# Linear-attention denominators from key sums multiplied into Q, and a rotation accumulated in place

**Trace summary.** One profiled execution on the slowest core, in us unless ns is written; L12 is line 12 of the kernel. 1 busy time (PEld: TensorE's weight loads), 2 busy tenths in 40 slices (PEclk: granted clock), 3 DMA queues, 4 the chain that ended last, 5 costly groups with the idle time before them and its releaser, 6 DMA issues.

```text
span 2617.6 us, 33276 instructions; the slowest of 8 cores (2603.5 to 2617.6 us)
## 1 busy us (share of the span) xinstructions
PE 2537.1 (97%) x12182; PEld 1166.1 (45%) x12182; DVE 1080.4 (41%) x1401; ACT 1159.4 (44%) x1319; POOL 74.9 (3%) x115
## 2 busy tenths in 40 slices
PE   5999999999989999999999999999999999999998
PEld 3444444444434444444444444444444444444443
DVE  6458887567654344444423333333331111111111
ACT  4546677755545432233336666666661111111111
POOL 1000000000000000000000000000000000000000
PEclk9999999999989999999999999999999999999999
DMA  7668777576645556455545444444543211222210
GB/s 259 210 197 243 215 246 225 197 230 235 225 160 221 225 182 236 184 208 224 202 159 177 163 172 172 175 173 159 185 161 137 109 53 73 109 109 93 109 65 33
DMA packets 79823, 452.14 MB, mean 173 GB/s; under 512 B 8880, under 2 KB 9008, under 8 KB 43952
## 3 DMA queue, kind: packets, MB, share of 16 engines
q1 hardware_dynamic: 63936, 359.82, 39.9%
q0 software_dynamic: 15728, 90.18, 9.6%
HBM read 393.35 MB, written 56.62 MB: 172 GB/s over the span
## 4 chain that ended last, share of the span: by engine, by line
PE 90%; DMA 3%; DVE 2%; ACT 2%; issue 1%; SPq 0%; ACTq 0%; DVEq 0%; POOLq 0%; POOL 0%
PE psa L697 23%; PE psb L697 22%; PE psb L703 12%; PE psa L703 12%; PE psa L521 9%; PE psa L607 4%; PE psb L607 2%; PE psa L506 2%; DMA arena<-w1s 1%; PE psb L486 1%; DVE arena L979 1%; DMA arena<-x 1%; PE psa L528 1%; ACT arena L757 1%; PE psa L529 1%
## 5 line engine op out<-in xcount | busy, mean ns | idle before, releaser
L697 PE MATMUL psa<-arena 128*128 128x512 bf16 x2880 | 632.5, 380 | 0.0
L697 PE MATMUL psb<-arena 128*128 128x512 bf16 x2752 | 601.5, 379 | 0.0
L697 PEld LDWEIGHTS psa<-arena 128*128 128x128 bf16 x2880 | 282.8, 98 | 342.0 <-issue 4.8
L697 PEld LDWEIGHTS psb<-arena 128*128 128x128 bf16 x2752 | 269.2, 98 | 324.3
L1133 DVE TENSOR_TENSOR arena<-arena 128x2048 bf16<-128x2048 bf16 (+1 forms) x129 | 204.9, 1588 | 424.7 <-ACT arena L877 424.5
L979 DVE BATCH_NORM_STATS2 arena<-arena 128x6 f32<-128x512 f32 x256 | 164.6, 681 | 503.0 <-ACT arena L936 473.4
L874 ACT ACTIVATE arena<-arena 128x2048 bf16<-128x2048 f32 (+1 forms) x132 | 263.3, 1995 | 107.0 <-PE psb L697 49.6
L521 PE MATMUL psa<-arena 128*128 128x512 bf16 x1280 | 308.2, 379 | 0.0
L703 PE MATMUL psa<-arena 128*128 128x512 fp8e4 x1408 | 305.2, 379 | 0.0
L703 PE MATMUL psb<-arena 128*128 128x512 fp8e4 x1408 | 305.2, 379 | 0.0
L906 ACT ACTIVATE arena<-psa 128x512 f32<-128x512 f32 x156 | 92.8, 597 | 470.5 <-DVE arena L1141 264.7
(11 more groups left out here) (104 smaller groups left out, 1615.2 us busy)
## 6 DMA issues: line engine op xcount, KB each, us to landing
arena<-w3s SPq DMA_DIRECT2D x88, 1024.0 KB, 5.0
arena<-w2s SPq DMA_DIRECT2D x60, 1024.0 KB, 7.0
arena<-w1s SPq DMA_DIRECT2D x88, 512.0 KB, 5.2
arena<-w1s SPq DMA_DIRECT2D x44, 1024.0 KB, 5.2
arena<-x POOLq DMA_DIRECT2D x32, 1024.0 KB, 7.1
arena<-w2s SPq DMA_DIRECT2D x56, 512.0 KB, 5.4
hids<-arena POOLq DMA_DIRECT2D x44, 512.0 KB, 6.9
arena<-wqk SPq DMA_DIRECT2D x40, 512.0 KB, 4.8
```

What stands on the lines that cost most here:

```text
L697: mm = pe.matmul(bank(unit_bank(s, tb)), qst[p % 3][:, 128 * d:128 * d + 128], q_all[:, d, 512 * tb:512 * tb + 512], start=(d == 0), stop= ...
```

**Timings so far.**

| | before |
|---|---|
| median of 3 runs | 2622.2 us (2619.76 to 2622.54) |
| the profiled execution's own time | 2619.19 us |
| its span, slowest of 8 cores | 2617.6 us (others from 2603.5) |
| TensorE busy, of the span | 2537.1 us (97%) |
| VectorE busy | 1080.4 us (41%) |
| ScalarE busy | 1159.4 us (44%) |
| TensorE waits, 0 to 620 us: transposes of x (L486) for VectorE's norm (L992) | 35.0 us, 4 times, longest 29.5 |
| the rotation (L528) for VectorE's elu (L1020) | 11.6 us, 9 times, longest 2.8 |
| the numerator (L557) for VectorE's output product (L1037) | 2.7 us, 4 times |

**Reference program.**

```python
q = q * cos + _rotate_half(q) * sin
k = k * cos + _rotate_half(k) * sin
qf = jax.nn.elu(q) + 1.0
kf = jax.nn.elu(k) + 1.0
def step(carry, inp):
    state, z = carry
    q_s, k_s, v_s = inp
    state = state + k_s[..., :, None] * v_s[..., None, :]
    z = z + k_s
    num = jnp.einsum('bhe,bhed->bhd', q_s, state)
    den = jnp.einsum('bhe,bhe->bh', q_s, z)[..., None] + EPS
    return ((state, z), num / den)
...
x = x + _layernorm(_L0_attn_ref(_layernorm(x, axis=-1), ...))
x = x + _layernorm(_L0_ffn_ref(_layernorm(x, axis=-1), ...))
```

**Patch.** The product with cosines is made in place in the PSUM bank of the unit's own sums, and the permutation's product is added to it there; the units rotate through three banks (1, 2, 0). The state's right half now holds, per chunk, the running sums of keys: the product of the chunk's keys with `mask` gives the sums up to each token, VectorE copies them, multiplies them into Q, and one product with `ones` gives the denominators; `below` (the strict lower triangle) later completes the sums for the next chunk. Of the weight pieces, strip units lose their sum on VectorE, units before 13 get a second piece, and the Wo stage gets 50 places for pieces instead of 40. The first tile is normalised before the second one's statistics, x tiles 1 to 3 are requested earlier among the wv pieces, and the order at the end of the units and one threshold's place are changed.

```diff
-                gamma(("u", r), "D")
-            elif r < 16:
-                gamma(("u", r), "AD"[r % 2] )
...
-            gamma(("b", i), "ADA" if i % 2 == 0 else "AD")
+            gamma(("b", i), "ADAD" if i < 2 else "ADA")
...
-                    pool.wait_ge(r_act, (4, 6, 7)[i - 1])
+                    pool.wait_ge(r_act, (2, 4, 6)[i - 1])
...
-                    mm = pe.matmul(bank(r % 2), w[:, 128 * d:128 * d + 128], xn_all[:, tb, d],
-                                   start=(d == 0), stop=(d == 15))
+                    mm = pe.matmul(bank(PB[r % 3]), w[:, 128 * d:128 * d + 128], xn_all[:, tb, d],
+                                   start=(d == 0), stop=False, skip_group_check=True)
...
             def rot(r):
                 pe.wait_ge(a_cs, r + 1)
-                after(pe, a_fin, r)
-                pe.matmul(bank(2), ident, qc, start=True, stop=False)
-                pe.matmul(bank(2), perm, qs, start=False, stop=True).then_inc(a_rot, 1)
+                pe.matmul(bank(PB[r % 3]), perm, qs, start=False, stop=True,
+                          skip_group_check=True).then_inc(a_rot, 1)
...
+            def update(j):
+                g, i = j // 16, j % 16
                 if i == 15:
                     return
+                pe.wait_ge(t_st, j + 1)
+                pe.matmul(bank(6, 0, 128), kt_of(j), v_all[:, i, 128 * g:128 * g + 128],
+                          start=False, stop=False, skip_group_check=True)
+                pe.matmul(bank(6, 128, 128), kt_of(j), below,
+                          start=False, stop=False, skip_group_check=True)
+
+            def key_sums(j):
                 pe.wait_ge(t_ke, j // 4 + 1)
+                after(pe, t_st, j)
+                pe.matmul(bank(6, 128, 128), kt_of(j), mask,
+                          start=(j % 16 == 0), stop=False, skip_group_check=True).then_inc(t_sc, 1)
+
+            def state(j):
                 if j > 0:
-                    pe.wait_ge(t_st, upd_count(j - 1))
-                kt = ktok[(j // 4) % 2][:, 128 * (i % 4):128 * (i % 4) + 128]
-                pe.matmul(bank(6, 0, 128), kt, v_all[:, i, 128 * g:128 * g + 128],
-                          start=(i == 0), stop=False, skip_group_check=True)
-                pe.matmul(bank(6, 128, 128), kt, ones,
-                          start=False, stop=False, skip_group_check=True).then_inc(t_sc, 1)
+                    update(j - 1)
+                key_sums(j)
...
                 after(pe, t_x, j)
-                mm = pe.matmul(bank(5), ones, sm[j % 2], start=True, stop=(i == 0))
-                if i > 0:
-                    mm = pe.matmul(bank(5), st[(j - 1) % 2][:, 128:256], qchunk(g, i),
-                                   start=False, stop=True)
-                mm.then_inc(t_nd, 1)
+                pe.wait_ge(t_qz, j + 1)
+                pe.matmul(bank(5), ones, qz, start=True, stop=True).then_inc(t_nd, 1)
...
-                if r < 2:
-                    pe.wait_ge(a_v, 15 + r)
-                else:
-                    pe.wait_ge(a_qb, r - 1)
+                if r in (0, 2):
+                    pe.wait_ge(a_v, 15 + r // 2)
+                after(pe, a_fin, r - 2)
...
             stat1(0)
-            for i in range(NT):
+            norm1(0)
+            stat1(1)
+            for i in range(1, NT):
...
+                dve.tensor_tensor(bank(PB[r % 3]), bank(PB[r % 3]), cos_t[:, 512 * tb:512 * tb + 512], OP.mult)
                 after(dve, a_rot, r)
-                dve.tensor_tensor(qc, qb[r % 2], cos_t[:, 512 * tb:512 * tb + 512], OP.mult)
...
             def state_copy(j):
-                if j % 16 == 15:
-                    return
-                dve.wait_ge(t_sc, upd_count(j))
+                c0 = 128 if j % 16 == 0 else 0
+                dve.wait_ge(t_sc, j + 1)
+                dve.tensor_copy(st[j % 2][:, c0:256], bank(6, c0, 256 - c0)).then_inc(t_st, 1)
+
+            def weighted_q(j):
+                dve.wait_ge(t_st, j + 1)
                 after(dve, t_nd, j)
-                dve.tensor_copy(st[j % 2], bank(6, 0, 256)).then_inc(t_st, 1)
+                dve.tensor_tensor(hv(qz), qchunk(j // 16, j % 16),
+                                  st[j % 2][:, None, 128:256].to_broadcast([128, 4, 128]),
+                                  OP.mult).then_inc(t_qz, 1)
```

More of the change, by code:

```diff
@@ L26 @@
 NW2A = 28
-ARENA_F32 = 52984
+ARENA_F32 = 53048
 Q0 = 0
@@ L126, in q_unit @@
     return 4 + 4 * ((r - 16) // 16) + r % 4, (r // 4) % 4
-def upd_count(j):
-    return 15 * (j // 16) + min(j % 16 + 1, 15)
 SEQ = ([2 * h for h in range(NA)] + [2 * h + 1 for h in range(NA)] + list(range(2 * NA, 2 * NHC)))
@@ L156 @@
 G2_AT = {p: [NW2A + 2 * p, NW2A + 2 * p + 1] for p in range(NG2 // 2)}
-G3_AT = {p: [k for k in range(3 * (p - 10) // 2, 3 * (p - 9) // 2) if k < NHC] for p in range(10, 40)}
+G3_AT = {p: [k for k in range(3 * (p - 8) // 2, 3 * (p - 7) // 2) if k < NHC] for p in range(8, 40)}
 P_G2, P_G3 = 9, 40
@@ L209, in build_nc @@
     sind = ext("sind", [128, S], BF16)
-    cst = ext("cst", [128, 512], BF16)
+    cst = ext("cst", [128, 640], BF16)
     y = nc.dram_tensor("y", [S, D], F32, kind="ExternalOutput").ap()
@@ L256, in build_nc @@
         qb = [b16(TMP + 3072 + 1024 * n, 512) for n in range(2)]
-        qc, qs = b16(TMP + 5120, 512), b16(TMP + 6144, 512)
+        qz, qs = b16(TMP + 5120, 512), b16(TMP + 6144, 512)
         ex = b16(TMP + 7168, 512)
@@ L260, in build_nc @@
         rc = f32(TMP + 10240, 512)
-        cst_t = b16(FIX, 512)
+        cst_t = b16(FIX, 640)
         ident, perm = b16(FIX, 128), b16(FIX + 256, 128)
[L263 to L267, removed]
+        ones, mask, below = b16(FIX + 512, 128), b16(FIX + 768, 128), b16(FIX + 1024, 128)
+        gcol = f32(FIX + 1280, 220)
+        onesf = f32(FIX + 2160, 128)
+        stats = [f32(FIX + 2672 + 96 * n, 24) for n in range(2)]
+        col = f32(FIX + 2864, 64)
         mv = [col[:, 2 * n:2 * n + 2] for n in range(2)]
@@ L319, in build_nc @@
         t_o, t_sc, t_st = sem("t_o"), sem("t_sc"), sem("t_st")
-        t_kt, t_ke = sem("t_kt"), sem("t_ke")
+        t_kt, t_ke, t_qz = sem("t_kt"), sem("t_ke"), sem("t_qz")
         xr_ld = [sem(f"xr_ld{n}") for n in range(2)]
@@ L344, in build_nc @@
         BR = [0, 1, 2, 7, 3, 4]
+        PB = [1, 2, 0]
         def parts(t):
@@ L505, in v_unit @@
                 for d in range(16):
-                    mm = pe.matmul(bank(i % 2), xn_all[:, i // 4, d, 128 * (i % 4):128 * (i % 4) + 128],
+                    mm = pe.matmul(bank((i + 1) % 2), xn_all[:, i // 4, d, 128 * (i % 4):128 * (i % 4) + 128],
                                    wvb[:, 512 * d:512 * d + 512], start=(d == 0), stop=(d == 15))
@@ L536, in scores, with kt_of @@
                           start=True, stop=True).then_inc(t_s, 1)
-            def state(j):
+            def kt_of(j):
+                return ktok[(j // 4) % 2][:, 128 * (j % 4):128 * (j % 4) + 128]
+            def update(j):
                 g, i = j // 16, j % 16
@@ L559, in num_den @@
                 if i > 0:
-                    pe.matmul(bank(4), st[(j - 1) % 2][:, 0:128], qchunk(g, i), start=False, stop=True)
+                    pe.wait_ge(t_st, j + 1)
+                    pe.matmul(bank(4), st[j % 2][:, 0:128], qchunk(g, i), start=False, stop=True)
                 after(pe, t_x, j)
-                mm = pe.matmul(bank(5), ones, sm[j % 2], start=True, stop=(i == 0))
-                if i > 0:
-                    mm = pe.matmul(bank(5), st[(j - 1) % 2][:, 128:256], qchunk(g, i),
-                                   start=False, stop=True)
-                mm.then_inc(t_nd, 1)
+                pe.wait_ge(t_qz, j + 1)
+                pe.matmul(bank(5), ones, qz, start=True, stop=True).then_inc(t_nd, 1)
             def k_tokens(b):
@@ L608, in wo_mm @@
                                  wo_t[:, oc, 512 * b:512 * b + 512], start=(oc == 0), stop=(oc == 15))
-            rot(NU - 1)
-            oc_next = 0
+            oc_at = [[0, 1], [2, 3], [4, 5, 6], [7, 8, 9], [10, 11], [12, 13], [14, 15]]
             for n in range(7):
@@ L618, in _ @@
                 if n == 0:
-                    pe.wait_ge(a_qb, NU)
+                    pe.wait_ge(a_fin, NU - 2)
                     pe.wait_ge(t_ke, 16)
-                    pe.wait_ge(t_o, 49)
                 if n == 1:
+                    pe.wait_ge(a_fin, NU - 1)
+                    for oc in range(2):
+                        wo_mm(0, oc, 1, 1)
+                if n == 2:
                     pe.wait_ge(a_fin, NU)
-                    for oc in range(2):
+                    for oc in range(4):
                         wo_mm(0, oc, 2, 2)
-                for oc in range(oc_next, oc_next + (4 if n == 6 else 2)):
+                for oc in oc_at[n]:
                     pe.wait_ge(r_act, PC.cast[("wo", 2 * oc + 1)])
-                    for b in ([0, 1, 3] if n == 0 else range(4)):
+                    for b in ([0, 3], [0, 1, 3])[n] if n < 2 else range(4):
```

(23 more changed lines are left out.)

**After the run.** Run time went down by 1.1%.

The changed kernel takes 2593.4 us (median of 4 runs, 2591.34 to 2595.93) beside 2621.72 us for the kernel before: a ratio of 0.9893, 95% interval 0.9876 to 0.9911, or 28 us less. The forecast said 2594 us, but the terms of its sum did not come out as written.

A forecast was written before the change was run, and what follows sets the result against it. The prediction took TensorE to bound the kernel where the change acts. It summed 2622 - 26 + 5 - 8 = 2593 us and predicted 2594 us, range 2582 to 2607 us.

The forecast's parts named there:

- About 26 us off TensorE, all on the path: Attention: 140 products of 512 columns removed at 0.215 us, 64 of 128 added at 0.06, about 26 us saved on TensorE.
- VectorE's unit of about 4.95 us: Attention unit: VectorE's work rises from 4.3 to about 4.95 us, while TensorE's unit falls to about 4.7 us.
- a give-back of 5 us: Some 34 units that also sum weights are bound by VectorE by 0.2 us; strip units catch up; 5 us lost.
- The two prices: VectorE's cosine product in float32 PSUM costs 0.69 us instead of 0.42; weighting Q adds a bfloat16 product of about 0.42.
- The rotation in place, counted as 80 products of TensorE: One 512-column product less on TensorE in each of the 80 rotations, at 0.215 us each, all on the path.
- 6 us gained: Between 160 and 200 us: TensorE's waits for a rotation's free bank shrink, with two weight pieces per unit and three banks.
- The FFN is untouched: The FFN stage: no change in time claimed.
- 2 us from the start and the tail: Start and tail: 2 us gained from the earlier first normalisation and the tail.

**Why the time was predicted right and the sum behind it wrong.**

The main cause of the 28 us is where the weight pieces lie, not the new arithmetic. The new places alone, in the kernel before, gave 2604.4 us, 18.5 us less than before; the whole change without them gave 2617.4 us, 5.5 us less. Together they give 2593.4 us, 28 us less. So the new arithmetic, the third bank and the new order bring 5.5 us alone and 11 us on top of the new places. That the forecast of 2594 us met the time is luck: its terms erred in both directions.

**"About 26 us off TensorE, all on the path": right in its size, wrong in where it lies.** 140 products of 512 columns less and 64 of 128 columns more did take 27 us from TensorE's busy time. But in attention VectorE took over the path in the units in which it also sums a piece of weights. There the stage from the rotation of unit 21 to that of unit 79 fell by 5.3 us, from 296.7 to 291.4, and 2.3 us of that the new places bring alone. With the old places it even rose, to 304.8 us.

**VectorE's unit of about 4.95 us and a give-back of 5 us: the step that failed.** The forecast took VectorE's busy share of the old unit, 4.3 us, added the dearer cosine product and the weighting of Q, and took the sum for the unit's length. The two prices were right (690 and 425 ns measured), though the terms 4.3, 0.27 and 0.42 make 5.0 and not 4.95. In the trace a unit with a sum of weights keeps VectorE busy for 4.90 us, but it lasts 5.18 us and 5.26 on average, where TensorE alone needs 4.70: 0.28 us of each go to operations that wait for the result of the one ahead, 0.17 us from the copy of the state to the weighting of Q and 0.10 us from the clip to elu. Nor did the units that cast a strip, which have no sum, make up for it: they ran at TensorE's 4.70 us, and TensorE met a late output product 38 times, 16.4 us in all. With VectorE's sums in the units cut to a quarter of their columns (409 instead of 1208 ns; the other weights of those pieces are left out) the changed kernel took 19.7 us less, 17.5 of it in attention; the kernel with the old arithmetic and the new places took the same time with short sums as with long (2604.9 beside 2604.4 us). So the give-back in attention was some 17 us, not 5.

**The rotation in place, counted as 80 products of TensorE, was worth nothing.** With the identity product and the bfloat16 cosine product put back the kernel took 2590.1 us, ratio 0.987 beside 0.989 for the change. It moves 0.215 us off TensorE and puts 0.27 us on VectorE, in units where VectorE is the one that is late: with it attention took 291.4 us, without it 286.6. What the denominators are worth without the third bank and the new order was not tried.

**"6 us gained" between 160 and 200 us, where strip units have two pieces instead of three: right, though not by a free bank.** Units 13 to 21 fell from 42.4 to 35.5 us with the moved pieces alone, and that kernel still has the one bank for all rotations. VectorE had stood 3.98 us before a sum whose piece was still in transit, with the cosine product and elu behind it.

**"The FFN is untouched": wrong, and it made up for part of the give-back.** The FFN's own products are (1839.4 and 1840.2 us from its first product to the end), but the way into it fell from 13.4 to 6.5 us. The Wo stage has more places for sums, so the last one comes in tile 12 instead of 14, the ring of weight buffers is free for the FFN's first strip earlier, and the signs that ScalarE makes of it hold up the normalisation in front of the last transposes for less time. With the last sum back in tile 14 the kernel took 2601.7 us, 8 us more, and the way into the FFN was 14.5 us.

**2 us from the start and the tail: too little.** The start gave 1.9 us, of which the moved pieces alone brought 1.1. The stage from the last rotation to Wo's last product gave 3.7 us, which they did not bring (255.3 beside 255.7 us). Which of the new order and the fewer products it is was not tried. A smaller term came out the other way: the first 13 units should have gained 13 x 0.215 = 2.8 us and took 53.6 us instead of 53.3. In them VectorE now sums a piece in each unit instead of in every second, and it waits for pieces in transit. With the old places they took 50.5 us, with the short sums also 50.5; but in the run with the last sum in tile 14, whose first 13 units are those of the change, they took 51.3, so how much of the 2.8 us is lost differs from run to run.

The total agreed because the errors met. Some 20 of TensorE's 26 us lie in attention by the forecast's own terms (an estimate from its counts of products), so less its 5 it expected 15 us there; attention gave 10 us less than that and the first 13 units 3 us less, against 7 us more at the FFN's entry and 3 at the start and the tail. The stage medians add up to 24 us, the two profiled executions differ by 25 and the medians of all runs by 28; where the last 3 us lie no trace shows.

**What to carry to other kernels.**

Before products are moved from a full TensorE to VectorE, add up VectorE's operations of one round in their program order, with the waits between dependent ones, and compare that with TensorE's new round. Here TensorE's new round was 4.70 us and VectorE's old one had 4.3 us of work, so there was room for 0.4 us, and 0.7 us was added, with 0.28 us of waits that no busy share shows. When background work (here sums over weights) shares a queue or a ring with work on the path, first look where it makes the path wait, and when it ends: moving it alone gave 18.5 us, all of the new arithmetic and order 11 us on top. When a change has several parts, run each alone; here the part that looked like bookkeeping was the larger one.

**What the runs showed of the hardware.**

A product in place on a PSUM bank in float32 costs VectorE 690 ns for 512 columns, no more than elu's operation that reads PSUM and writes SBUF (692 ns), and a bfloat16 product with one operand repeated over four heads costs 425 ns, beside 415 ns for one without. In the attention unit that was traced from 305.60 us on, consecutive VectorE operations that don't wait overlap by 0.08 to 0.09 us (307.73 + 0.68 = 308.41, the next one starts at 308.33), but one that waits for a result of the operation before starts 0.1 to 0.2 us after its end (306.80 + 0.41 = 307.21, then 307.39; and 310.39 + 0.28 = 310.67, then 310.78).
